# Attention with a feed-forward block on 8 cores: values held back behind the next scores, and V of the later head pairs projected in six passes

## What was changed

Part one: in a slot with side work the values due are put off to the next group, behind its three banks of scores (not at a segment's ends). One value half from there may still come ahead of the side work, where that fills a pair of half-row matmuls. Part two: V of pairs 4 and 5 is projected in passes 0 to 2 and that of pairs 6 and 7 in passes 3 to 5, 256 columns of the weights at a time; a token tile takes its turn in two of the three passes, with two of its four blocks of 128 tokens in each. A piece is now eight matmuls of 256 columns in place of four of 512. The layout of V in HBM and in SBUF follows the order of the tokens, V is staged in four small buffers in place of two large ones, and is stored in 128 DMAs in place of 16.

```diff
+        self.VHALF = {}
+        for kt in range(self.KT):
+            for first in (0, 3):
+                for i, p in enumerate(p for p in range(3) if p != kt % 3):
+                    self.VHALF[first + p, kt] = i
...
-            if hp < 4:
+            if (hp, kt) in cfg.VHALF:
                 stream.append(("V", kt, 2))
...
+    MOVED = set()
+    for g in range(len(GROUPS) - 1):
+        hp, t = slot_of(g) or (0, -1)
+        if t in PLAN[hp] and all(g not in (last_values(v // KC), last_values(v // KC - 1) + 2)
+                                 for v in VALUES[g]):
+            VALUES[g + 1] = VALUES[g] + VALUES[g + 1]
+            VALUES[g] = []
+            MOVED.add(g)
...
-                    elif kind == "V" and place(hp, i) % 4 == 3:
-                        g = place(hp, i) // 4
-                        pool.wait_ge(b_vst, place(hp, i) + 1)
-                        pool.dma_start(
-                            out=v_sp[4:8, :, hp, (i // 4) * 520:(i // 4 + 1) * 520]
-                            .rearrange("t p m -> p t m"),
-                            in_=vsb[g % 2].rearrange("p (t m) -> p t m", t=4)
-                        ).then_inc(b_vsp[g % 2], 16)
+                    elif kind == "V":
+                        n = VUSE[hp, i]
+                        at = (4 * i + 2 * cfg.VHALF[hp, i]) * 130
+                        pool.wait_ge(b_vst, n + 1)
+                        for b in range(2):
+                            pool.dma_start(out=v_sp[4 + 2 * (hp // 3) + b, :, at:at + 260],
+                                           in_=vsb[n % 4][:, b * 260:(b + 1) * 260]
+                                           ).then_inc(b_vsp[n % 4], 16)
...
+                if kind == "V":
+
+                    c4, off = 2 * cfg.VHALF[hp, kt] + part, hp // 3 * 256
+                    for cc in range(NCC):
+                        xt = xb[x_buf(n)][:, cc * 512 + c4 * 128:cc * 512 + (c4 + 1) * 128]
+                        r = pe.matmul(ps_j[:, part * 256:(part + 1) * 256], xt,
+                                      wv_sb[1][:, cc * 512 + off:cc * 512 + off + 256],
+                                      start=(cc == 0), stop=(cc == NCC - 1))
+                    return r
...
-                    else:
-                        r = pe.matmul(ps_j[:, :], xt[:, hp * 128:(hp + 1) * 128],
-                                      wv_sb[1][:, cc * 512:(cc + 1) * 512], start=st, stop=en)
...
-                last = (u + k - 1) % 2
-                due = [(v, half) for v in VALUES[g] for half in (1 - last, last)]
+                for half in range(2):
+                    due[half] += VALUES[g]
+
+                half = 1 - (u + k - 1) % 2
                 if slot_of(g) is not None and slot_of(g)[1] in PLAN[u // UPH]:
-                    if due and halves % 2 == 1:
-
-                        value_half(*due.pop(0))
+                    if halves % 2 == 1 and (due[half] or g in MOVED):
+
+                        if not due[half]:
+                            early = VALUES[g + 1].pop(0)
+                            due = [[early], [early]]
+                        value_half(due[half].pop(0), half)
...
-                for v, half in due:
-                    value_half(v, half)
-                    halves += 1
+                if not VALUES[g]:
+                    continue
+                while due[0] or due[1]:
+                    if due[half]:
+                        value_half(due[half].pop(0), half)
+                        halves += 1
+                    half = 1 - half
```

More of the change, by code:

```diff
@@ L132, in build_program @@
     xT_sp = nc.dram_tensor("xT_spill", [KT, 128, NCC * 512], BF16).ap()
-    v_sp = nc.dram_tensor("v_spill", [HP, 128, 4, 16 * 130], BF16).ap()
+    v_sp = nc.dram_tensor("v_spill", [HP, 128, KC * 130], BF16).ap()
     ctx_sp = nc.dram_tensor("ctx_spill", [FRAME, D], F32).ap()
@@ L209, in build_program @@
     psa_n = pst(esa, "psa_n", [128, 512])
-    vsa5 = [v.rearrange("p (b c k h d) -> p b c k h d", b=2, c=4, k=4, h=2) for v in vsa]
+    vsa5 = [v.rearrange("p (b k h d) -> p b k h d", b=2, k=16, h=2) for v in vsa]
     a_const = sem("a_const")
@@ L343, in _ @@
             for b in range(2):
-                pool.memset(vsa5[b][:, :, :, :, :, 64:65], 1.0).then_inc(a_ones, 1)
+                pool.memset(vsa5[b][:, :, :, :, 64:65], 1.0).then_inc(a_ones, 1)
                 pool.memset(v5[:, b, :, :, 64:65], 1.0).then_inc(a_ones, 1)
@@ L364, in _ @@
                     for b in range(2):
-                        pool.dma_start(out=v_sp[2 + b, :, :, g * 520:(g + 1) * 520],
-                                       in_=vsa[g % 2].rearrange("p (b c m) -> p b c m", b=2, c=4)
-                                       [:, b, :, :]).then_inc(a_vsp[g % 2], 16)
+                        pool.dma_start(out=v_sp[2 + b, :, g * 2080:(g + 1) * 2080],
+                                       in_=vsa[g % 2][:, b * 2080:(b + 1) * 2080]).then_inc(a_vsp[g % 2], 16)
                 if kind == "K" and kt == 6:
@@ L539, in v_evict @@
                 bb = bvb_sb[:, 0:512].rearrange("p (b h d) -> p b h d", b=4, h=2)
-                dve.tensor_tensor(v5[:, :, c4 * 16 + kt, :, 0:64], ps[:, 0:2], bb[:, 0:2],
+                dve.tensor_tensor(v5[:, :, m, :, 0:64], ps[:, 0:2], bb[:, 0:2],
                                   ALU.add)
-                dve.tensor_tensor(vsa5[g % 2][:, :, c4, kt % 4, :, 0:64], ps[:, 2:4], bb[:, 2:4],
+                dve.tensor_tensor(vsa5[g % 2][:, :, m % 16, :, 0:64], ps[:, 2:4], bb[:, 2:4],
                                   ALU.add).then_inc(a_vfree, 1)
@@ L589, in build_program @@
     ptb_sb = sbt(esb, "ptb_sb", [128, 128], BF16)
-    vsb = [sbt(esb, f"vsb{i}", [128, 4 * 4 * 130], BF16) for i in range(2)]
+    vsb = [sbt(esb, f"vsb{i}", [128, 2 * 2 * 130], BF16) for i in range(4)]
     ctxT = [sbt(esb, f"ctxT{i}", [128, 512], F32) for i in range(2)]
@@ L599, in build_program @@
     ps_j = pst(esb, "ps_j", [128, 512])
-    vsb5 = [v.rearrange("p (b k h d) -> p b k h d", b=4, k=4, h=2) for v in vsb]
+    vsb5 = [v.rearrange("p (b k h d) -> p b k h d", b=2, k=2, h=2) for v in vsb]
     b_xin = [sem(f"b_xin{i}") for i in range(3)]
@@ L606, in build_program @@
     b_vin = [sem(f"b_vin{i}") for i in range(2)]
-    b_vsp = [sem(f"b_vsp{i}") for i in range(2)]
+    b_vsp = [sem(f"b_vsp{i}") for i in range(4)]
     b_vst = sem("b_vst")
@@ L668, in build_program @@
         VALUES[max(g, last_values(seg - 1) + 2) if seg > 0 else g].append(v)
-    def v_at(c):
-        return (c % 4) * 16 + c // 4
+    MOVED = set()
[6 more added lines that the diff above has]
+            MOVED.add(g)
     def x_tile(n):
@@ L691, in build_program @@
     QSQ = {}
+    VUSE = {}
     uses = 0
@@ L701, in build_program @@
                     ROTATED[place(hp, KT - 1 if kind == "QB" else i)] += 1
+                if kind == "V":
+                    VUSE[hp, i] = len(VUSE)
                 if kind in ("Q", "QB"):
@@ L723, in tile_used @@
         hp, kt = n // KT, x_tile(n)
[L724 to L728, removed]
+        last = JUSE[hp, "QB", 0] if kt == KT - 1 else 0
+        return max([last] + [JUSE[hp, kind, kt] for kind in ("K", "V", "Q")
+                             if (hp, kind, kt) in JUSE])
     with nc.Block("phB") as blkB:
@@ L762, in load_v @@
                 if hp >= 4:
[L763 to L766, removed]
+                    for i in range(4):
+                        sp.wait_ge(b_vsp[i], 32 * 8 * (hp // 2 - 1))
+                sp.dma_start(out=v_sb[:, hp % 2 * KC * 130:(hp % 2 + 1) * KC * 130], in_=v_sp[hp]
                              ).then_inc(b_vin[hp % 2], 16)
@@ L771, in _ @@
                     load(hp * KT + kt)
-                    if kt == 2 and hp + 1 in (2, 3, 5, 6, 7):
+                    if kt == 2 and hp + 1 in (2, 3, 4, 5, 7):
                         load_v(hp + 1)
-                if hp + 1 == 4:
-                    load_v(4)
+                if hp + 1 == 6:
+                    load_v(6)
         @blkB.gpsimd
@@ L788, in _ @@
             for b in range(2):
[L789 to L792, removed]
+                pool.dma_start(out=v_sp[2 + b, :, g * 2080:(g + 1) * 2080],
+                               in_=vsa[g % 2][:, b * 2080:(b + 1) * 2080]).then_inc(a_vsp[g % 2], 16)
+            for b in range(4):
                 pool.memset(vsb5[b][:, :, :, :, 64:65], 1.0).then_inc(b_ones, 1)
@@ L825, in _ @@
                 if hp == 5:
-                    pool.wait_ge(b_jfull, JUSE[3, "V", KT - 1])
+                    load_ffw(wv2t_d, wv2_sb)
+                elif hp == 6:
+                    pool.wait_ge(b_jfull, JUSE[max(VUSE)[0], "V", max(VUSE)[1]])
                     load_ffw(wrt_d, wv_sb)
-                elif hp == 6:
-                    load_ffw(wv2t_d, wv2_sb)
                 elif hp == 7:
@@ L909, in value_half @@
                 r = pe.matmul((ps_x, ps_y)[half][0:65, :],
-                              v4[half * 64:half * 64 + 64, hp % 2, v_at(c), h * 65:h * 65 + 65],
```

(19 more changed lines are left out.)

## The computation

```python
q = hidden_states @ Wq + bq          # (2, 8192, 1024); k and v alike
...
q = q * cos_pos + _rotate_half_interleaved(q) * sin_pos      # k alike
scores = jnp.einsum('bhqd,bhkd->bhqk', q, k) / jnp.sqrt(jnp.asarray(HD, hidden_states.dtype))
probs = jax.nn.softmax(scores, axis=-1)
ctx = jnp.einsum('bhqk,bhkd->bhqd', probs, v)
...
x = _layernorm(x + _L0_attn_ref(x, ...), axis=-1)
x = _layernorm(x + _L0_ffn_ref(x, ...), axis=-1)
```

## Baseline

| | before |
|---|---|
| time, three runs | 2715.23 us median |
| the profiled execution | 2713.03 us, span 2711.4 us on its slowest core |
| spans of the 8 cores | 2687.9 to 2711.4 us |
| TensorE (PE) busy | 2378.8 us, 88% of the span |
| ScalarE (ACT) busy | 2265.1 us, 84% |
| VectorE (DVE) busy | 983.8 us, 36% |
| GpSimd (POOL) busy | 405.7 us, 15% |

### Profiler output for the unedited kernel

One profiled execution on the slowest core, in us unless ns is written; L12 is line 12 of the kernel. 1 busy time (PEld: TensorE's weight loads), 2 busy tenths in 40 slices (PEclk: granted clock), 3 DMA queues, 4 the chain that ended last, 5 costly groups with the idle time before them and its releaser, 6 DMA issues. The chain is left out here.

```text
span 2711.4 us, 46672 instructions; the slowest of 8 cores (2687.9 to 2711.4 us)
## 1 busy us (share of the span) xinstructions
PE 2378.8 (88%) x17032; PEld 1034.8 (38%) x17032; DVE 983.8 (36%) x2279; ACT 2265.1 (84%) x1964; POOL 405.7 (15%) x402
## 2 busy tenths in 40 slices
PE   5989999999999999999889989998999888745777
PEld 2333433343434433443334334433443334322333
DVE  3663343333433333433343324332433100016563
ACT  2439989999999998999899999999999999963444
POOL 1111111001110011111110111011101000015553
PEclk9999999999999999999999999999999999977899
DMA  7978278213332332133323333333332200021211
GB/s 198 254 212 196 52 161 220 82 67 114 110 93 84 110 109 59 71 101 103 106 100 116 113 71 112 110 115 63 113 113 77 36 5 5 5 101 62 94 63 62
DMA packets 78754, 273.63 MB, mean 101 GB/s; under 512 B 24516, under 2 KB 26820, under 8 KB 57670
## 3 DMA queue, kind: packets, MB, share of 16 engines
q1 hardware_dynamic: 48246, 223.26, 24.1%
q0 software_dynamic: 30288, 47.39, 9.6%
HBM read 250.50 MB, written 46.34 MB: 109 GB/s over the span
## 5 line engine op out<-in xcount | busy, mean ns | idle before, releaser
L1057 ACT ACTIVATE pt_sb<-ps_s,mhat_sb 128x1024 bf16<-128x1024 f32 (+1 forms) x1643 | 2055.3, 1332 | 137.4 <-PE ps_s L894 117.4
L909 PE MATMUL ps_x<-pt_sb,v_sb 64*65 64x512 bf16 x4096 | 1191.0, 381 | 12.8 <-DVE ctxT L1078 11.4
L909 PE MATMUL ps_y<-pt_sb,v_sb 64*65 64x512 bf16 x4096 | 1167.1, 381 | 5.9 <-DVE ctxT L1078 5.9
L894 PE MATMUL ps_s<-qd,kd 64*128 64x512 bf16 x4096 | 868.0, 378 | 153.8 <-ACT pt_sb L1057 151.3
L909 PEld LDWEIGHTS ps_y<-pt_sb,v_sb 64*65 64x65 bf16 x4096 | 404.1, 108 | 336.0 <-issue 154.3
L909 PEld LDWEIGHTS ps_x<-pt_sb,v_sb 64*65 64x65 bf16 x4096 | 414.5, 108 | 148.5 <-issue 66.0
L894 PEld LDWEIGHTS ps_s<-qd,kd 64*128 64x128 bf16 x4096 | 254.2, 95 | 500.6 <-issue 373.4
L853 POOL TENSOR_TENSOR ksq<-kpre 128x512 bf16<-128x512 bf16 x112 | 115.6, 1037 | 1251.1 <-PE ps_j L961 678.5
L1100 DVE TENSOR_SCALAR kpre<-ps_j,bk_sb 128x512 bf16<-128x512 f32 x112 | 84.0, 750 | 489.4 <-PE ps_j L934 489.4
L934 PE MATMUL ps_j<-xb,wk_sb 128*128 128x512 bf16 x896 | 233.9, 384 | 6.1 <-DMA wq_sb<-wq 5.0
L1076 DVE COPY ctxT<-ps_x 65x512 f32<-65x512 f32 x64 | 44.0, 687 | 375.9 <-PE ps_x L909 246.4
(11 more groups left out here) (146 smaller groups left out, 1551.5 us busy)
## 6 DMA issues: line engine op xcount, KB each, us to landing
xb<-xT_spill SPq DMA_DIRECT2D x96, 1024.0 KB, 5.2
xf<-x_t SPq DMA_DIRECT2D x32, 1024.0 KB, 11.7
cs_sb<-cs SPq DMA_DIRECT2D x128, 256.0 KB, 2.7
xT_spill<-xb SPq DMA_DIRECT2D x16, 1024.0 KB, 10.2
xb<-x_t POOLq DMA_DIRECT2D x13, 1024.0 KB, 12.8
v_sb<-v_spill SPq DMA_DIRECT2D x6, 2080.0 KB, 8.8
v_spill<-vsb POOLq DMA_DIRECT2D x16, 520.0 KB, 5.7
ctx_spill<-ctxn POOLq DMA_DIRECT2D x32, 256.0 KB, 2.8
```

The lines of the kernel that those rows point to most:

```text
L894: return pe.matmul(ps_s[:, bank * 512:(bank + 1) * 512], kd[hp % 2][h][row:row + 64, (w // 2) * 128:(w // 2 + 1) * 128], qd[hp % 2][h][row ...
L909: r = pe.matmul((ps_x, ps_y)[half][0:65, :], v4[half * 64:half * 64 + 64, hp % 2, v_at(c), h * 65:h * 65 + 65], pt_sb[half * 64:half * 64 ...
L1057: act.activation(pt_sb[:, (u % 15) * 512:(u % 15 + k) * 512], ps_s[:, (u % 5) * 512:(u % 5 + k) * 512], AF.Exp, bias=mhat_sb[:, hp:hp + 1] ...
```

## Forecast, written ahead of the run

Attention has TensorE and ScalarE almost level, ScalarE idling mostly for three-bank scores; side cycles in a row are TensorE-bound. Savings 4 x 5 + 10 = 30, less 3, take 27 us off 2715: about 2688, 8 in 10 between 2645 and 2713.

## Measured

Change in run time: +0.52%.

The changed kernel takes 2727.09 us (median of 8 runs; before 2715.0 us, 8 runs). The ratio is 1.0052, with a 95% interval of 1.0040 to 1.0063: slower by half a per cent. The profiled execution took 2727.52 us, with a span of 2725.9 us on the slowest core.

The account below looks back on a forecast made before the run.

Parts of the forecast that it names:

- It takes the values of two banks out of the path to the three-bank scores: Part one, attention side cycles: three-bank scores no longer wait behind two banks' values; no work removed, four matmuls (0.45 us) come behind.
- That is slack, not speed: Side cycles in a row stay TensorE-bound at 2.7 us; only the first two or so behind a free cycle cost ScalarE nothing.
- should lose most of its 15 us, say 10: Pair 6, side work in runs of two: part one's slack takes about 10 of its 15 us of wait.
- Pairs 0 to 3 from 20 us of wait each to 15: Part two leaves these pairs about 84 side cycles for 95, so each saves 5 us of wait.
- 14 unchanged: Pairs 4 and 5, with 84 side cycles for 64 under part two, keep 14 us of wait each.
- The weight loads: V projection in 256-column pieces: twice as many weight loads, a few hundredths of a us a piece, 3 us for all.
- The slower case as it was named: Delayed two-bank scores, 0.1 us on each of 128 pieces, pairs 4 and 5 at 20 us, no gain from slack: about 2730.

## Review

### Why the prediction was wrong

The prediction was 2688 us, a gain of 27 us, with a range of 2645 to 2713. The kernel measured 2727.09 us where it had taken 2715.0, slower by 0.52%, with an interval of 0.40 to 0.63%.

**The main cause, which the prediction did not see.** Part one does more than put values off. Where a half-row matmul has no partner ahead of the side work, it fetches a value half from the next group of units, and in 25 places that half is the first of a new segment (64 units of one head and one query tile). It must wait for VectorE to copy out the old context (two instructions of 0.69 us). TensorE stands still for 1.1 to 1.6 us, with side work and the next three banks' scores behind it, and ScalarE with it. These 25 halves waited 35.9 us for that copy, where the same halves had waited 0.5 us before; TensorE's wait for it rose from 17.3 to 54.9 us in all. ScalarE's idle time before the exponentials of the scores right behind such a place was 0.2 us in the kernel before, 35.1 in the changed one, and 0.2 again without the halves. With these halves taken out of the changed kernel it took 2699.81 us, a ratio of 0.9946 in place of 1.0052: the halves cost 29 us. With these halves put into the kernel before, together with the second halves of the same values, it took 2752.25 us, 1.41% more. Removed and added, the cause is shown. The Trainium skill, TensorE: Matmul & The Clock Gate, section Step-by-step: what each phase is for, says that matmuls stay in program order and only weight loads are pulled ahead; the trace agrees, as the side work started 0.30 us after the waiting half and not before it. The step that failed is the sentence "It takes the values of two banks out of the path to the three-bank scores": the diff was read for what it takes off that path, and not for what its `early` branch puts on it, a wait for VectorE that the sum put at nothing.

**"That is slack, not speed", and pair 6, which "should lose most of its 15 us, say 10".** Slack did help, but its size and its place were wrong. With part one alone and without those halves the kernel was faster by 0.77% (ratio 0.9923, 0.9888 to 0.9959). But ScalarE's idle time in pair 6 went only from 14.9 to 12.8 us, and the larger gain came where part one was given none, in pairs 0 to 3 (89.6 to 81.8) and 4 and 5 (28.5 to 24.7). These are sums over the traces of the time between exponentials, mean of the eight cores. The prediction put all idle time down to side work and the values of two banks. Sorted by place (the groups from one before to four behind the end of a segment, against all others), 68.1 of the 137 us before lay at the ends of segments, 56 of them in the two groups behind the one in which the first values of the new segment stand together; that term was missing. Part one reached the other share: 69.0 us before, 50.3 with part one alone, 54.2 in the changed kernel. The ends of segments went from 68.1 to 105.1 us in the changed kernel, which is more than its whole loss; without the halves they stood at 76.3.

**Pairs 0 to 3 from 20 us of wait each to 15, pairs 4 and 5 "14 unchanged".** With part two alone, V in six passes and the values where they were, the four pairs gained 7.2 us together (89.6 to 82.4), where 20 were forecast. Pairs 4 and 5, which have 86 pieces of side work each for 64, lost 14.7 (28.5 to 43.2), where nothing was counted; the kernel became slower by 0.23% (1.0011 to 1.0035). On top of part one it is the same: without the halves pairs 0 to 3 idled 73.7 us for the 81.8 of part one alone, and pairs 4 and 5 36.7 for 24.7. So part two moved the wait with the pieces and gave back less than it cost. That the move of the pieces is the reason, and not the stores and the layout that came with it, is argued from these sums and not shown by a run.

**The weight loads.** The prediction held twice as many loads to be cheap, 3 us in all. They were: V's matmuls took 134.0 us in all for 132.7.

**The slower case as it was named,** two-bank scores delayed and 256-column pieces dearer, is not what happened. The wait before two banks rose by 4.9 us with part one alone, within a net gain, and the pieces cost 1.3 us. Its price does not add up either: 0.1 us on each of 128 pieces and 6 us more in each of two pairs make 25 us, so 2740 with nothing gained elsewhere, and not 2730. The kernel came out near that number by another way than the one that was given a price, and without the 25 halves it was 15 us faster than before, where 27 were forecast.

### What to carry to other kernels

When a change reorders work on an engine that runs in order, list every instruction that now comes earlier as well as those that come later, and ask of each what it waits for; one matmul moved ahead to fill a half-empty slot held TensorE for about 1.4 us where it crossed a dependence, 25 times. A test over an empty list is true, so a rule written for "all values of this group" also takes the groups that have none. Before pricing a wait, sort it by place: half of the idle time that was put down to side work (68.1 of 137 us) stood at segment ends.

### What the hardware showed beside it

TensorE's clock fell after stalls as short as these. Stretches of the changed kernel around another of the 25 places, where a value half waited 1.49 us for the copy of the old context (busy us and instructions by engine, PEclk third from the end), and what happened in them (start us, duration us, in brackets the idle time before):

```profile
1851.90:1854.40 2.50, 1.01 (x8) 0.56 (x9) 1.91 (x6) 1.97 (x2) 0.00 (x0) 1.00 1.00 316
1854.50:1857.90 3.40, 3.40 (x18) 1.26 (x14) 0.55 (x2) 1.54 (x1) 2.17 (x3) 0.50 0.92 305
1858.00:1861.40 3.40, 3.06 (x27) 1.34 (x27) 0.95 (x3) 2.84 (x3) 1.78 (x3) 1.00 0.92 318
```

```profile
1853.57 0.37 PE L920 MATMUL ps_y<-pt_sb,v_sb 64*65 64x512 bf16 x1 [1.49 <-DVE ctxT L1104]
...
1854.92 0.63 PE L920 MATMUL ps_y<-pt_sb,v_sb 64*65 64x512 bf16 x1
...
1855.22 1.54 ACT L1083 ACTIVATE pt_sb<-ps_s,mhat_sb 128x1536 bf16<-128x1536 f32 x1 [1.36 <-PE ps_s L905]
1855.35 0.63 PE L920 MATMUL ps_y<-pt_sb,v_sb 64*65 64x512 bf16 x1
...
1858.18 1.11 ACT L1083 ACTIVATE pt_sb<-ps_s,mhat_sb 128x1024 bf16<-128x1024 f32 x1 [1.41 <-PE ps_s L905]
```

The granted clock is 0.50, the lower level of 1.2 GHz, from 1854.5 to 1857.9 us. Pairs of values follow each other at 0.43 us, where at another such place, without a fall of the clock, it was 0.21 (from 1781.84 to 1782.05). ScalarE idles 1.36 us before the three banks, and then 1.41 us more before the next two; at that other place it idled 1.54 us before the three banks and not at all before the next two. The Trainium skill, TensorE: Matmul & The Clock Gate, section Part 1: The HAM clock gate, names 1.2 GHz and 2.4 GHz as the two states that one will see; the rows agree, as the granted clock of all eight cores in this execution is 0.50 or 1.00 and nothing else.

In the attention stage of this core the clock stood at the lower level for 6 stretches of 23.9 us in all before, and for 19 stretches of 64.8 us after; in 17 of the 19, but in only 1 of the 6, TensorE had idled 1.0 us or more just before. In the mean of the eight cores it stood there for 17.5 us before, 56.7 after, and 18.4 with the 25 halves taken out. Of the 200 places with such a half on the eight cores, 131 were followed by no such stretch and cost ScalarE 1.87 us on average over the next seven exponentials, and 69 were followed by one and cost 2.88. By these, an estimate: about 69 / 8 x 1.01 = 9 us of the 29 us is the clock and the rest the stall itself; it is read from one execution, and no run took the two apart.
